# Positions for the second part: in front of the odd turns instead of every second place

**Profile.** One profiled execution on the slowest core, in us unless ns is written; L12 is line 12 of the kernel. 1 busy time (PEld: TensorE's weight loads), 2 busy tenths in 40 slices (PEclk: granted clock), 3 DMA queues, 4 the chain that ended last, 5 costly groups with the idle time before them and its releaser, 6 DMA issues. The chain is left out here.

```text
span 2684.6 us, 34009 instructions
## 1 busy us (share of the span) xinstructions
PE 2548.5 (95%) x12584; PEld 1813.2 (68%) x12584; DVE 1451.5 (54%) x2307; ACT 1232.9 (46%) x2022; POOL 446.9 (17%) x415
## 2 busy tenths in 40 slices
PE   8999999999999999888999989989999998998998
PEld 7765556555665556434878768768787877776776
DVE  3355624563456624555356666665454655755743
ACT  3233443344334442345464654644655545555553
POOL 3110011100110010001011341341110213412401
PEclk9999999999999999987999999999999999999999
DMA  3000000000000000300402202204234041031141
GB/s 94 20 24 18 19 24 24 24 13 24 24 25 20 8 16 16 79 5 13 68 12 37 43 1 40 40 17 91 51 63 63 1 63 17 2 62 32 24 72 32
DMA packets 428930, 88.71 MB, mean 33 GB/s; under 512 B 343008, under 2 KB 428768, under 8 KB 428768
## 3 DMA queue, kind: packets, MB, share of 16 engines
q1 hardware_dynamic: 428768, 86.55, 16.2%
HBM read 27.78 MB, written 16.78 MB: 17 GB/s over the span
## 5 line engine op out<-in xcount | busy, mean ns | idle before, releaser
L1483 DVE TENSOR_TENSOR pg<-pexp,pg 128x1024 fp32r<-128x1024 f32 x256 | 318.2, 1243 | 501.3 <-ACT pg L1031 501.3
L1199 DVE TENSOR_REDUCE mpart<-psum 128x2 f32<-128x1024 f32 (+1 forms) x288 | 335.7, 1166 | 374.0 <-PE psum L626 297.2
L975 ACT ACTIVATE prob<-psum 128x1024 f32<-128x1024 f32 (+1 forms) x288 | 282.1, 982 | 438.4 <-PE psum L658 304.8
L519 PE MATMUL psum<-pg,t_planes 128*128 128x512 f32 x1024 | 412.4, 403 | 19.8 <-DVE stash L1294 18.3
L1031 ACT ACTIVATE pg<-pexp 128x1024 fp32r<-128x1024 f32 x256 | 271.7, 1061 | 331.3 <-PE psum L521 330.3
L520 PE MATMUL psum<-pg,t_planes 128*128 128x512 f32 x1024 | 406.6, 397 | 0.0
L521 PE MATMUL psum<-pg,t_planes 128*128 128x512 f32 x1024 | 406.5, 397 | 0.0
L519 PE MATMUL psum<-xn_planes 128*128 128x512 f32 x640 | 259.9, 406 | 18.0 <-DVE stash L1246 10.4
L519 PE MATMUL psum<-planes,w2h 128*128 128x512 f32 x576 | 261.8, 455 | 0.0
L520 PE MATMUL psum<-xn_planes 128*128 128x512 f32 x640 | 252.4, 394 | 0.0
L521 PE MATMUL psum<-xn_planes 128*128 128x512 f32 x640 | 252.4, 394 | 0.0
(11 more groups left out here) (231 smaller groups left out, 4127.1 us busy)
## 6 DMA issues: line engine op xcount, KB each, us to landing
kept<-kept SPq DMA_DIRECT2D x496, 64.0 KB, 2.3
kept<-stash SPq DMA_DIRECT2D x144, 64.0 KB, 2.3
xin<-in_x SPq DMA_DIRECT2D x32, 256.0 KB, 3.2
obuf<-in_x SPq DMA_DIRECT2D x32, 256.0 KB, 2.8
after_layer<-obuf SPq DMA_DIRECT2D x32, 256.0 KB, 2.2
xt_a<-after_layer SPq DMA_DIRECT2D x4, 1024.0 KB, 8.2
xt_b<-after_layer SPq DMA_DIRECT2D x4, 1024.0 KB, 10.5
out_x<-xt_a SPq DMA_DIRECT2D x16, 256.0 KB, 3.0
```

Of the source, the lines that this page charges most:

```text
L519: mm(o, wh, xh, start=start, stop=False)
L975: a(prob[:, e % 4, :, w0:], psum[:, exp_bank(g, i):exp_bank(g, i) + 2, w0:], ACT.Exp).then_inc(S["exp_done"], 1)
L1199: red(mpart[:, 2 * tp:2 * tp + 2, kc], psum[:, bank:bank + 2, 0:width], AX.X, ALU.max).then_inc(S["s_drained"], 1)
L1483: tt(Pl[:, n % 2], pexp[:, n % 2], Ph[:, n % 2].bitcast(F32), ALU.subtract).then_inc(S["pl_ready"], 1)
```

**Starting point.**

- median of 3 runs: 2689.47 us (2686.38 to 2693.49)
- profiled execution, time: 2686.33 us
- profiled execution, span: 2684.6 us
- TensorE busy: 2548.5 us (95%)
- VectorE busy: 1451.5 us (54%)
- ScalarE busy: 1232.9 us (46%)
- mean granted TensorE clock: 0.982

**Reference program.**

```python
# layer 0, per batch of N = 4096 pixels
c3 = a * sigmoid(b)                      # from two 3x3 convolutions
q, k, v = f @ Wq + bq, f @ Wk + bk, f @ Wv + bv
dot = q k^T / 4, strictly lower triangle only
probs = exp(dot - rowmax) / (sum + 1e-10)
x = x + c3 + tile(probs @ v, 8) @ W3 + b3
# layer 1 (and 3), per batch
q = xs.reshape(B, C * R * R, hw)         # R = 2
energy = einsum('bci,bcj->bij', q, q)
d = sqrt(diagonal(energy)); energy = energy / (d[:, :, None] * d[:, None, :])
out = gamma * einsum('bcj,bij->bci', q, softmax(energy)) + xs
```

**Patch.** The places of the eight positions calls in step 32 are taken from the turns: each place that holds an odd turn gets one, and there are eight of these. Before, they were at places 8, 10, 12, 14, 16, 18, 20, 22; that is in front of turns 2, 4, 5, 6, 8, 9, 11, 12. After, they are at places 6, 9, 12, 15, 18, 21, 24, 26; that is in front of turns 1, 3, 5, 7, 9, 11, 13, 15. The same table is read by TensorE, ScalarE and VectorE.

```diff
-QT_AT = {8 + 2 * kk: kk for kk in range(2 * 4)}
+QT_AT = {u: kk for kk, u in enumerate(u for u in range(STEPS) if any(i % 2 for i in share(NG, u)))}
```

**Forecast.** The order of handovers was taken to bound the stage, as no engine is full. Six pairs save 7.8 us, less 0.4 and 1.1 us at the ends, net about 6.3 us: 2683 us, range 2677.5 to 2688.0.

**Effect.** The kernel needs nearly the same time, 0.37% less.

The changed kernel takes 2679.12 us (median of 20 runs, 2669.75 to 2686.49); the kernel before, beside it, 2688.78 us (20 runs, 2682.99 to 2694.62). The ratio is 0.9963, 95% interval 0.9953 to 0.9973: 9.7 us or 0.37% faster. The profiled execution took 2676.69 us, with a span of 2674.9 us (before 2684.6).

What follows compares the result with a forecast made beforehand.

Steps and rivals of the forecast that it cites:

- A pair of turns falls from 5.9 to 4.6 us at half clock: Turns 2 to 14: six pairs of turns go from 5.9 to about 4.6 us each, saving 7.8 us.
- TensorE is the bound of the pair, as 2 x 0.79 + 1.06 + 1.86 us: After the change, two scores, positions and weighted values on TensorE bound a pair at 4.5 us; ScalarE's chain is 4.2.
- TensorE's row of two jobs and ScalarE's copy and squares are both paid for in front of an even turn: Before even turns, positions add 1.06 us to 1.86 us on TensorE; ScalarE spends 1.20 us before its exponential.
- Neighbouring positions that wait for the low part: Before turns 4, 5, 6; 8, 9; 11, 12: the second positions also wait for VectorE's low part; no separate size.
- First positions 0.4 us dearer, last ones 1.1 us: Stage ends: positions before turn 1 cost 0.4 us, those before turn 15 1.1 us, as no exponential covers them.
- The clock stays at half in the likeliest case: Over the changed turns, the saving was worked out at TensorE's half clock; faster by over 0.3% got chance 0.28.
- The sum of 6.3 us: Whole stage: 7.8 us saved over six pairs, against 0.4 and 1.1 us at the ends, net about 6.3 us.
- some 3 us more: Changed turns: a clock rising with a fuller TensorE saves this extra, with ScalarE's chain bounding a pair at 4.0 us.
- A fuller TensorE raises the clock: Changed turns: the clock may rise with a fuller TensorE, saving some 3 us more, the way past 0.3%.
- Everything behind the stage waits for it: After the stage: all later work waits for it, so the net saving of about 6.3 us reaches the end.
- The way named to a slower time: Next stage and second part's start: the clock stays low, giving back more than 6 us: 2693 us; slower chance 0.03.

**Why the prediction was right, and where it was short.**

The main cause, as measured, is the order of the work. Positions (four transposes on TensorE, then copy and squares on ScalarE) stood mostly in front of even turns, where TensorE does them right behind the weighted values of an odd turn and ScalarE ahead of the even turn's exponential. TensorE's part is not hidden at all there, and ScalarE's only in part. In front of odd turns they fill TensorE's wait for the even turn's exponential, and cost nothing. The profile shows turns 2 to 14 at 24.1 us where they took 35.4 us. With the very same spacing on the even turns these turns took 35.1 us and the kernel 2690.8 us, as slow as before (ratio 1.0009, 1.0000 to 1.0017); on the odd turns it took 2679.1 us. A part of the gain passes through TensorE's clock, which rose with the new order.

- **A pair of turns falls from 5.9 to 4.6 us at half clock.** The 4.6 is right: 4.63 us was measured. The 5.9 was no half-clock figure: it averages a stretch with a granted clock of 0.64, part of which ran at full clock. Six pairs at 4.63 us are 27.8 us, 7.6 us less than before; the forecast had 7.8 us.
- **TensorE is the bound of the pair, as 2 x 0.79 + 1.06 + 1.86 us.** The sum comes near for partly the wrong reason. It counts the positions as TensorE time in the row, but they are not on the path: from an even turn's scores to the odd turn's it took 2.04 us with them, and 2.04 us without them between turns 0 and 1 of the kernel before. The measured pair is that 2.04 us through ScalarE's exponential, and 2.59 us of scores and weighted values.
- **TensorE's row of two jobs and ScalarE's copy and squares are both paid for in front of an even turn.** Right, and now in shares: the evenly spread even places took 6.15 us a pair; with ScalarE's part moved behind the exponential 5.70 us; in front of odd turns 4.63 us. TensorE's part is 1.07 us, ScalarE's 0.45 us.
- **Neighbouring positions that wait for the low part were named as a part of the cost.** They are one, whose share was not isolated. In the kernel before, TensorE waited 1.48, 0.93 and 1.92 us for the low part in front of turns 5, 6 and 9; turns 8 to 9 took 3.77 us, against 2.49 us where no positions stood in front of turn 9. But taking all neighbours away with every position on an even turn won nothing. With ScalarE's part moved behind the exponential in the kernel before, TensorE waited 3.17 us for the low part in front of turn 9, and the kernel took 2690.5 us.
- **First positions 0.4 us dearer, last ones 1.1 us.** The first is right: turns 0 to 2 took 0.5 us more. The last was mis-sized: 0.2 us more. Turns 14 and 15 have no exponential, but each has a maximum of 1.23 us on VectorE, and these two hide most of the positions between the scores.
- **The clock stays at half in the likeliest case.** This is the step that failed. The sum of 6.3 us was worked out at half clock throughout, and the rise was priced at "some 3 us more" (six times 4.6 - 4.0 us are 3.6) and held for less likely, so a gain over 0.3% got a chance of 0.28 only, and that is what was measured (0.37%). The clock rose: 0.88 over turns 2 to 14, against 0.64. A pair then takes 3.88 us (4.0 was estimated), and the twelve turns 24.1 us, 3.7 us under the 27.8 us at half clock. Placement 7.6, clock 3.7, ends of the stage -0.7, the stretch behind 0.5: 11.1 us in the profiled execution, of which a later start of the stage, in a part that the change does not touch, took 1.4 us. The split is one of bookkeeping, as the 35.4 us before held full-clock turns too. The measured 2679.12 us lies inside the range of 2677.5 to 2688.0 us, 3.9 us below the forecast of 2683 us.
- **How much of the 9.7 us goes with the clock.** At the same mean granted clock over the span, 0.984, seven runs of the changed kernel took 2679.0 to 2681.8 us (median 2681.2) and five of the kernel before 2682.8 to 2684.0 us (median 2683.7): 2.4 us apart. The rest of the 9.7 us goes with a higher mean clock (median 0.984 against 0.982). That does not price the order at 2.4 us, since a half-clock stage that gets shorter raises the mean by itself; it says that most of the gain goes with less time spent at half clock. How order and clock divide it was not isolated.
- **A fuller TensorE raises the clock, but only together with the right places does that pay.** Extra transposes in four waits of the kernel before went with a clock of 0.73 over turns 2 to 14 in one profiled execution and brought no difference that can be measured (2687.1 us, ratio 0.9995, 0.9983 to 1.0006). With positions on even turns and extra transposes on the odd ones the twelve turns had 0.82 and took 30.8 us, the kernel 2688.8 us, as a pair takes 4.52 us even at full clock.
- **Everything behind the stage waits for it, so the gain reaches the end.** Right: from the first product of the second part to the end both profiles have 1427.8 us.

The way named to a slower time, a clock that stays low into the next stretch, did not come here (28.1 us against 28.6), but it occurs: that stretch ran at 0.63 or 0.64 and took 32 to 33 us in the profiled executions of both kernels with extra transposes and of the one with evenly spread even turns and ScalarE's part behind the exponential. Two of these three executions were among the slowest of their kernel. With the even turns alone, and with only ScalarE's part moved, it took 29.5 and 29.7 us. Why the changed kernel was spared (0.76) was not isolated, and these are single profiled executions.

**What to carry to other kernels.**

Side work in a stage bound by handovers belongs where its engine waits, not where the places are evenly numbered: read for each engine what it does right before and right behind each slot, and keep a second job away from the slot that already covers the partner's latency. Even spreading on the wrong turns brought nothing here. And price such a stage at both levels of TensorE's clock, since a shorter, denser stage may also get the higher one; filling the waits with useless work raised the clock of the stage but did not measurably shorten the kernel.

**What the runs showed of the hardware.**

The clock differs between executions of one program, and the time with it: the changed kernel took 2669.8 us in the run with a mean granted clock of 0.989 and 2686.5 us in the one with 0.982. Its spread over 20 runs is 16.7 us, more than the gain of the change, which only the medians of many runs show.

Extra matmuls against the identity in TensorE's waits, and nothing else changed, went with a higher granted clock: with positions on even turns the median of the mean granted clock went from 0.981 (0.978 to 0.983) to 0.984 (0.981 to 0.986) over 11 runs each, and over turns 2 to 14 of the profiled executions from 0.60 to 0.82. By the Trainium skill, page "TensorE: Matmul & The Clock Gate", section "Part 4: PE-mode transpose", a transpose in transpose mode does not count as busy for the clock in the same way. Whether these transposes run in that mode the profile, which shows them as matmul records, does not tell; for them the measurement decides: adding them lifted the clock. The same page of the Trainium skill, Part 1, section "What's actually happening", has the throttled state as the default and activity as what releases it. The runs agree: with the odd turns' waits filled the twelve turns had 0.82, with them empty 0.60.
